# Mamba block and two local-attention layers on eight cores: q and k projected four heads at a time, laid out through DRAM

### What does this kernel compute?

```python
# a Mamba block with 64 states, then two layers (DIM 128, 8 heads of 64, windows of 64 tokens)
def rotate_half(x):
    x1, x2 = jnp.split(x, 2, axis=-1)
    return jnp.concatenate([-x2, x1], axis=-1)
...
h = shift_token(x)
q, k, v = jnp.split(h @ wqkv, 3, axis=-1)            # 512 columns each
q, k = l2norm(q) * qs, l2norm(k) * ksc
q = q * cos * scale + rotate_half(q) * sin * scale
k = k * cos / scale + rotate_half(k) * sin / scale
o = local_attention(q, k, v)                          # own window and the one before
x = x + o @ wo
h = layernorm(shift_token(x)) @ w1 + b1               # a, g = split(h)
x = x + (a * gelu(g)) @ w2 + b2
```

### What does the change do?

The columns of q and k are put in another order on the host: a group of four heads (a quad) gives two matmuls of 128 columns, one with the first halves of its four heads, one with the second halves. Both go to two banks, and the rotation combines the two banks, so there is no second projection with exchanged halves. There are 8 steps for each layer instead of 16, k before q. Each step squares two banks, makes two products over both banks on VectorE, and one addition over both on GpSimd into `rot` (four buffers). SyncE writes each `rot` buffer to the DRAM tensor `rotated` and reads it back into `kT` (one DMA) or `qbd` (four DMAs). The tables have 8 planes instead of 4 (2560 KB instead of 1280 KB for each layer), `w_rot` and its preparation are gone, some tiles share memory, and the C rows of the scan are held in two pieces that are loaded in turn.

```diff
-FFN_IN_PROJ = {0: [("norm", 1, 0)], 1: [("ag", 1, 0)], 3: [("ag", 1, 1)], 4: [("ag", 1, 2)], 6: [("w2", 1, 0)]}
-
-
-VALUES_AT = {8: (0, 1), 9: (2,), 10: (3,), 11: (4,)}
-ACT_NORM_AT = 8
-DVE_NORM_AT = {9: (0, 1), 10: (2, 3)}
-QUERY_NORMS_AT = 12
-INV_AT = {12: (0, 1), 13: (2, 3)}
-SCALED_AT = {13: (0, 1), 14: (2, 3)}
-LATE_INV_AT = {1: range(0, 4)}
-
-PREPARE_AT = range(11, 17)
+FFN_IN_PROJ = {0: [("norm", 1, 0), ("ag", 1, 0)], 1: [("ag", 1, 1)], 2: [("ag", 1, 2)], 3: [("w2", 1, 0)]}
+
+
+VALUES_AT = {4: (0, 1), 5: (2, 3), 6: (4,)}
+NORM_AT = 4
+DVE_NORM_AT = {5: (0, 1), 6: (2, 3)}
+QUERY_NORMS_AT = 7
+INV_AT = {7: (0, 1), 8: (2, 3)}
+SCALED_AT = {8: (0, 1, 2, 3)}
+LATE_INV_AT = {2: range(0, 4)}
+
+PREPARE_AT = range(5, 9)
...
+            return {"qkv": take(3 * INNER), "o": take(PAIRS * D), "1": take(2 * HID),
+                    "2": take(FB * D), "tables": take(8 * AW)}
...
+        qbd = carve(PAIRS * (NWIN + 1) * P).rearrange("p (a w h n) -> p a w h n", a=PAIRS, w=NWIN + 1, h=2)
         kT = carve3(PAIRS, AW)
         vtok = carve3(NWIN, INNER)
-        oT = carve3(PAIRS, OWN)
-        qrot = carve(4 * CW).rearrange("p (s a n) -> p s a n", s=2, a=2)
-        qcos, qsin = qrot[:, :, 0, :], qrot[:, :, 1, :]
-        qsq = carve3(SQUARES, CW)
-        ex, pT, pr = (carve3(2, BANK) for _ in range(3))
+        parts_all = carve(8 * CW)
+        parts = parts_all.rearrange("p (s t a n) -> p s t a n", s=2, t=2, a=2)
+        oT = parts_all[:, 0:PAIRS * OWN].rearrange("p (a n) -> p a n", a=PAIRS)
+        rot = carve(ROTS * 2 * CW).rearrange("p (s a n) -> p s a n", s=ROTS, a=2)
+        squares_all = carve(max(SQUARES * 2 * CW, 6 * BANK))
+        qsq = squares_all[:, 0:SQUARES * 2 * CW].rearrange("p (s a n) -> p s a n", s=SQUARES, a=2)
+        ex, pT, pr = (squares_all[:, 2 * BANK * k:2 * BANK * (k + 1)].rearrange("p (a n) -> p a n", a=2)
+                      for k in range(3))
...
+                if k >= 2:
+                    sp.wait_ge(s["hc_ok"], (k - 1) * C_PIECE)
+                sp.dma_start(C_up[:, k % 2], c_rows[states].unsqueeze(0).broadcast_to([P, C_PIECE, UPRIGHT]))\
                     .then_inc(c_in[k], 16)
...
+            def rotated_out(l, st):
+
+                n = STEPS * l + st
+                ch, j = st // BLOCKS, st % BLOCKS
+                width = CCOLS[ch][1] - CCOLS[ch][0]
+                sp.wait_ge(s["raw_ok"], n + 3)
+                sp.dma_start(rotated[l, ch, j, :, 0:width].rearrange("(p a) n -> p a n", a=2),
+                             rot[:, n % ROTS, :, 0:width]).then_inc(rot_out[n % ROTS], 16)
+
+            def rotated_in(l, st):
+
+                n = STEPS * l + st
+                ch, j = st // BLOCKS, st % BLOCKS
+                Q = j % QUADS
+                (c0, c1), q0 = CCOLS[ch], FCOLS[ch][0]
+                src = rotated[l, ch, j].rearrange("(a r) n -> r a n", a=2)
+                sp.wait_ge(rot_out[n % ROTS], 16 * (n // ROTS + 1))
+                if j < QUADS:
+                    sp.dma_start(kT[:, 2 * Q:2 * Q + 2, c0:c1], src[:, :, 0:c1 - c0]).then_inc(k_in[ch][Q], 16)
+                else:
+                    if n == QUADS:
+                        sp.wait_ge(s["qbd_ok"], 1)
+                    for a in range(2):
+                        for h in range(2):
+                            rows = slice(h * DH, (h + 1) * DH)
+                            sp.dma_start(qbd[rows, 2 * Q + a, q0 // WIN:c1 // WIN, h, :],
+                                         src[rows, a, q0 - c0:c1 - c0].rearrange("r (w n) -> r w n", n=WIN))\
+                                .then_inc(q_in[ch][Q], 16)
+
             for l in range(LAYERS):
-                sp.wait_ge(s["v_ok"], ATILES * (l + 1) + 2)
-                sp.dma_start(vtok[0:WIN, 1:NWIN:2, :], vtok[WIN:P, 0:NWIN - 1:2, :]).then_inc(s["v_moved"], 16)
-                sp.dma_start(vtok[WIN:P, 1:NWIN:2, :], vtok[0:WIN, 2:NWIN:2, :]).then_inc(s["v_moved"], 16)
...
-                col = (j // PAIRS) * INNER + (j % PAIRS) * P
                 if j == 0:
                     pe.wait_ge(s["hs_ok"], NC2 * l + ch + 1)
                 pe.wait_ge(s["halves_ok"], STEPS * l + st + 1)
-                bank = 2 * (st % 2)
-                pe.matmul(ps[:, bank, 0:c1 - c0], w_qkv[l][:, col:col + P], hs[:, c0:c1], start=True, stop=True)
-                pe.matmul(ps[:, bank + 1, 0:c1 - c0], w_rot[l][:, col:col + P], hs[:, c0:c1],
-                          start=True, stop=True).then_inc(s["qk_ps"], 1)
+                for half in range(2):
+                    col = (2 * j + half) * P
+                    mm = pe.matmul(ps[:, 2 * (st % 2) + half, 0:c1 - c0], w_qkv[l][:, col:col + P], hs[:, c0:c1],
+                                   start=True, stop=True)
+                mm.then_inc(s["qk_ps"], 1)
...
+            def norms(l, ch):
+
+                pe.wait_ge(s["sq_ok"], STEPS * l + (ch + 1) * BLOCKS + 2)
                 width = CCOLS[ch][1] - CCOLS[ch][0]
-                for hp in range(PAIRS):
-                    mm = pe.matmul(ps[hp * GRP:(hp + 1) * GRP, 4 + ch, 0:width], heads[:, kind, :],
-                                   qsq[:, (first + hp) % SQUARES, 0:width], start=(kind == 0), stop=(kind == 1),
-                                   skip_group_check=True)
+                for half in range(2):
+                    for j in range(BLOCKS):
+                        mm = pe.matmul(ps[j * GRP:(j + 1) * GRP, 4 + ch, 0:width], heads[:],
+                                       qsq[:, j, half, 0:width], start=(half == 0), stop=(half == 1),
+                                       skip_group_check=True)
                 mm.then_inc(s["ss_ps"], 1)
...
-                if (w + 1) % CWIN in (0, 1):
+                if w in (0, CWIN - 1):
                     pe.wait_ge(s["k_ok"], PAIRS * (NC2 * l + (w + 1) // CWIN + 1) + 1)
+                    for Q in range(QUADS):
+                        pe.wait_ge(q_in[(w + 1) // CWIN][Q], 64 * (l + 1))
...
-                act.activation(qsq[:, st % SQUARES, 0:width], ps[:, 2 * (st % 2), 0:width], ACT.Square).then_inc(s["sq_ok"], 1)
+                bank = 2 * (st % 2)
+                act.activation(qsq[:, st % SQUARES, :, 0:width], ps[:, bank:bank + 2, 0:width], ACT.Square)\
+                    .then_inc(s["sq_ok"], 1)
...
+                act.activation(scaled_tables(l, part), scaled_tables(l, part), ACT.Copy, scale=qv[:, l, part:part + 1])\
+                    .then_inc(weights_ok[l], 1)
...
+            def products(l, st):
+
                 ch, j = st // BLOCKS, st % BLOCKS
                 n = STEPS * l + st
-                t = 2 * (j // PAIRS)
                 c0, c1 = CCOLS[ch]
                 if st == 0:
                     dve.wait_ge(weights_ok[l], N_SCALED)
                 dve.wait_ge(s["sq_ok"], n + 3)
                 dve.wait_ge(s["raw_ok"], n + 1)
-                if second_heads(n - 1) > 0:
-                    dve.wait_ge(s["q_ok"], second_heads(n - 1))
-                dve.tensor_tensor(qrot[:, st % 2, :, 0:c1 - c0], ps[:, 2 * (st % 2):2 * (st % 2) + 2, 0:c1 - c0],
-                                  tables[l][:, t:t + 2, c0:c1], ALU.mult).then_inc(s["halves_ok"], 1)
+                bank = 2 * (st % 2)
+                both = ps[:, bank:bank + 2, 0:c1 - c0]
+                dve.tensor_tensor(parts[:, st % 2, 0, :, 0:c1 - c0], both, tables[l][:, j // QUADS, 0, :, c0:c1], ALU.mult)
+
+                dve.tensor_tensor(parts[:, st % 2, 1, ::-1, 0:c1 - c0], both, tables[l][:, j // QUADS, 1, :, c0:c1],
+                                  ALU.mult).then_inc(s["halves_ok"], 1)
...
-            def second_head(l, st):
-
-                ch, j = st // BLOCKS, st % BLOCKS
-                q0, (c0, c1) = FCOLS[ch][0], CCOLS[ch]
-                rows, win = slice(DH, P), "p (w i) -> p w i"
-                dve.wait_ge(s["qbd_ok"], 1)
-                dve.wait_ge(s["halves_ok"], STEPS * l + st + 3)
-                dve.tensor_tensor(qbd[rows, j, q0 // WIN:c1 // WIN, WIN:],
-                                  qcos[rows, st % 2, q0 - c0:c1 - c0].rearrange(win, i=WIN),
-                                  qsin[rows, st % 2, q0 - c0:c1 - c0].rearrange(win, i=WIN), ALU.add).then_inc(s["q_ok"], 1)
...
-                dve.wait_ge(s["raw_ok"], STEPS * l + ch * BLOCKS + PAIRS + hp + 3)
+                dve.wait_ge(k_in[ch][hp // 2], 16 * (l + 1))
...
-                ch, j = st // BLOCKS, st % BLOCKS
-                hp, n = j % PAIRS, STEPS * l + st
-                c0, c1 = CCOLS[ch]
+                ch, n = st // BLOCKS, STEPS * l + st
+                width = CCOLS[ch][1] - CCOLS[ch][0]
                 pool.wait_ge(s["halves_ok"], n + 3)
-                if j >= PAIRS:
-                    pool.tensor_tensor(kT[:, hp, c0:c1], qcos[:, st % 2, 0:c1 - c0], qsin[:, st % 2, 0:c1 - c0], ALU.add)\
-                        .then_inc(s["raw_ok"], 1)
-                else:
-
-                    q0, rows, win = FCOLS[ch][0], slice(0, DH), "p (w i) -> p w i"
```

(11 more changed lines are left out.)

### What does the profiler show before the change?

The page is one execution under the profiler, slowest core; times in us unless marked ns, Lnnn a source line. Parts: engine busy times, 40 slices in busy tenths (PEclk is TensorE's granted clock), DMA queues, the critical chain, the costliest instruction groups (busy, mean ns, idle before and its releaser), DMA issues. The chain is left out here.

```text
span 510.9 us, 7155 instructions; the slowest of 8 cores (506.5 to 510.9 us)
## 1 busy us (share of the span) xinstructions
PE 407.7 (80%) x2128; PEld 251.9 (49%) x2128; DVE 421.2 (82%) x759; ACT 347.2 (68%) x598; POOL 343.3 (67%) x267
## 2 busy tenths in 40 slices
PE   7898367777777777777777777788998988998985
PEld 4645334444444444444444444446556866556863
DVE  1747999999999999999999999955587856577843
ACT  2149478888888888888888888861555842535831
POOL 2240299999999999999999999951552324342310
PEclk9799569999999999999999999997998999997999
DMA  8701663443634534634335333001530000030000
GB/s 213 194 0 22 187 145 124 125 145 124 145 124 125 144 125 109 160 125 144 124 124 144 123 124 123 5 0 40 188 82 2 1 1 1 1 84 0 3 0 23
DMA packets 17032, 46.96 MB, mean 92 GB/s; under 512 B 2402, under 2 KB 5140, under 8 KB 16740
## 3 DMA queue, kind: packets, MB, share of 16 engines
q1 hardware_dynamic: 16532, 46.11, 31.0%
q0 software_dynamic: 176, 0.33, 0.4%
q10 hardware_dynamic: 288, 0.08, 0.1%
HBM read 44.11 MB, written 0.57 MB: 87 GB/s over the span
## 5 line engine op out<-in xcount | busy, mean ns | idle before, releaser
L1441 POOL TENSOR_TENSOR arena<-arena 128x836 f32<-128x836 f32 x128 | 248.0, 1958 | 29.5 <-DVE arena L1138 29.5
L1182 DVE TENSOR_TENSOR_SCAN arena<-ps,arena 128x580 f32<-128x580 f32 x128 | 181.9, 1421 | 2.4
L866 ACT ACTIVATE ps<-arena 128x1024 f32<-128x1024 f32 x128 | 143.2, 1119 | 42.4 <-DVE arena L1182 31.8
L567 PE MATMUL ps<-ident,arena 128*128 128x128 f32 x512 | 82.5, 284 | 71.1 <-DVE arena L1182 55.3
L574 PE MATMUL ps<-arena,ident 128*128 128x512 f32 x256 | 132.3, 599 | 0.7 <-ACT arena L876 0.7
L567 PEld LDWEIGHTS ps<-ident,arena 128*128 128x128 f32 x512 | 55.0, 143 | 133.7 <-DVE arena L1182 107.2
L876 ACT ACTIVATE arena<-ps,arena 128x256 f32<-128x256 f32 x256 | 104.8, 459 | 1.3 <-PE ps L567 1.2
L1173 DVE SCALAR_TENSOR_TENSOR arena<-ps,arena 128x444 f32<-128x444 f32 x128 | 76.1, 595 | 0.6 <-DVE arena L1165 0.6
L1493 POOL TENSOR_TENSOR arena<-arena 128x512 f32<-128x512 f32 x18 | 18.7, 1041 | 38.5 <-DVE arena L1308 38.5
L574 PEld LDWEIGHTS ps<-arena,ident 128*128 128x128 f32 x256 | 39.2, 193 | 1.4 <-ACT arena L876 1.4
L581 PEld LDWEIGHTS ps<-arena,ident 128*128 128x128 f32 x128 | 24.1, 188 | 31.1 <-issue 14.0
(11 more groups left out here) (196 smaller groups left out, 559.9 us busy)
## 6 DMA issues: line engine op xcount, KB each, us to landing
arena<-b_rows SPq DMA_DIRECT2D x64, 512.0 KB, 4.1
arena<-c_rows SPq DMA_DIRECT2D x8, 272.0 KB, 6.6
arena<-arena SPq DMA_DIRECT2D x4, 512.0 KB, 5.6
first_weights<-in_k_tables SPq DMA_DIRECT2D x1, 1280.0 KB
arena<-in_k_tables SPq DMA_DIRECT2D x1, 1280.0 KB
first_weights<-in_ffn_wqkv SPq DMA_DIRECT2D x1, 768.0 KB
arena<-in_ffn_wqkv SPq DMA_DIRECT2D x1, 768.0 KB
xT<-in_x SPq DMA_DIRECT2D x2, 256.0 KB, 4.6
```

The costliest lines, as they stand in the source:

```text
L567: mm = pe.transpose(bank[:, b * DI + m * P:b * DI + (m + 1) * P], hst[G % STATES][:, m, tokens], ident[:])
L866: act.activation(decay(m), steps[:, m, :], ACT.Exp, scale=A[:, m, G:G + 1]).then_inc(s["da_ok"], 1)
L1182: dve.tensor_tensor_scan(hst[G % STATES][:, m, :], decay(m)[:, WARM:], dBu[G % 3][:, m, WARM:], start[:, G % 2, m:m + 1], ALU.mult, ALU.ad ...
L1441: pool.tensor_tensor(dBu[G % 3][:, m, EARLY:], du[:, m, EARLY:], B_row[G % ROWS_B][:, EARLY:], ALU.mult)\
```

### How long did it take before?

| | value |
|---|---|
| median of 3 runs | 514.12 us (512.03 to 515.0) |
| the profiled execution | 512.97 us, span 510.9 us |
| TensorE busy | 407.7 us (80%) |
| VectorE busy | 421.2 us (82%) |
| ScalarE busy | 347.2 us (68%) |
| GpSimd busy | 343.3 us (67%) |
| HBM read, written | 44.11 MB, 0.57 MB |

### What was expected?

The prediction took the projection's step loop as nearly closed on TensorE, so its work counts. From 514.1 us it took 7 us of second-layer gain and added 5 us of first-layer loss: about 512 us, range 502 to 522 us.

### Did it help?

The edit cost 5.1% of the run time.

The kernel became slower: 539.24 us median of 10 runs, against 513.44 us for the kernel before in the same series. The ratio is 1.0507 (95% interval 1.048 to 1.0533), about 26 us. The profiled execution took 539.44 us; its slowest core has a span of 537.7 us.

A forecast was written before the change was run, and what follows sets the result against it.

The forecast's parts named there:

- TensorE's removed work is 10 us a layer on the path: Both projection stages: 16 of 32 matmuls gone per layer, about 10 us of TensorE, so projection alone ends 8 to 10 us earlier.
- The second layer gains 7 us, after 3 us of stall: Second layer: 3 us of stall expected from the trip through DRAM, leaving a net gain of about 7 us.
- The trip costs 5 to 6 us in the first layer: First layer: writes queue behind the second layer's weights; last q lands at about 401 us, needed by 395; 5 to 6 us lost.
- the 20 us from the fifth step's write to the last q read: SyncE's serial writes and reads: k steps 3.5 to 4 us, q steps 5 to 5.5 us, about 20 us in all.
- The scan does not change: Scan: should not change, because its C rows are asked for three to four states ahead.
- The strongest way to the other side: Both layers: 256-byte pieces of the q reads land slowly, SyncE's chain stretches, 521 us; slower by over 0.5% had chance 0.38.

### Why was the prediction wrong?

The forecast was 512 us with a range of 502 to 522 us, faster or no change in 62 cases of 100. The kernel took 539.24 us, 5.07% more than before.

**The main cause.** Two things of nearly equal size. The first is a wait for data on their way through DRAM: in the first layer TensorE stood 13.7 us ahead of the fifth window's scores for the last q block. SyncE issued each write, waited for it and only then went on, with two moves of v ahead of the last write. With the same DMAs issued in another order, writes as soon as their sums were there and the moves of v last, the kernel took 527.8 us instead of 539.24 us (ratio 1.0277), so this order cost about 12 us. It cost that much because the first write also lay behind the second layer's weights: with that load left out and the order kept, the kernel took 528.74 us. The second is that the halved projection work bought no time and left TensorE idle: with the whole trip left out the kernel still took 527.14 us (1.0272), 14 us more than before. Of these 14 us, filler matmuls that kept the clock up gave back about 6, and moving the feed-forward pieces of the second projection one step later gave back 4.4; about 3 are not explained. The forecast had 5 us of loss in the first layer and 7 us of gain in the second. Between the profiles the first layer lost 16.6 us and the second, with what follows it, 9.6 us.

**TensorE's removed work is 10 us a layer on the path.** The forecast took 16 of 32 projection matmuls off TensorE in each layer and let the stage end 8 to 10 us earlier. This step failed, and it carried the whole gain. In the first layer the size of the work was right: the last projection ended at 372.6 us, 9 us earlier than before. But the first scores began at 383.56 us, against 383.00 us before. In the kernel before, the norms of the first chunk, their exponent, the inverses and the query norms were done in between the last eight projection steps, and TensorE was busy with projections meanwhile. With four steps left for them they stand behind the projection: 3.9 us of waiting for VectorE's norm piece, then 7 us of small matmuls. The wait was 3.9 us too in the run without the second layer's load. In the second layer the last projection ended 29.0 us after the first began, instead of 32.3 us, and the same chain then took 11.2 us up to the first scores, instead of 1.4 us. The projection was the cover of this chain as much as a cost. That is read from the traces; no run moved the chain alone. A part of its length is that VectorE's norm piece took 1.51 us when one of GpSimd's additions ran beside it, and 0.30 us when none did. In the first layer it had none beside it, but VectorE stood 2.3 us for a sum of GpSimd's, which had waited 7.9 us for the first write to DRAM; without the trip TensorE's wait there was 5.25 us, so the trip did not make it. A TensorE that was 96% busy in that stretch (28.3 of 29.6 us) was read as a bound, and the chain of norms under it was not looked at.

**The clock.** The forecast left it out. The granted clock of the first projection fell from 0.94 to 0.79 of full speed, and that of the second from 1.00 to 0.81. After an idle stretch of 3.9 to 5.3 us the pair of inverse matmuls took 1.8 to 2.1 us; with filler matmuls in the idle stretch of the first layer it took 1.1 us, and the granted clock from the last projection to the first scores, 0.65 without them, was 0.91 from the first filler on. Nine fillers made the kernel without the trip about 6 us faster (1.0272 to 1.0150), and the kernel with the trip, the better order and the feed-forward pieces one step later 3.5 us faster (1.0225 to 1.0157, intervals that overlap). The Trainium skill, TensorE: Matmul & The Clock Gate, "What's actually happening", puts it this way round: the throttled state is the default, activity releases it, and the two clocks are 1.2 and 2.4 GHz. The 2.1 and 1.1 us agree with the two levels. The Trainium skill, TensorE: Matmul & The Clock Gate, "Seeing it yourself", warns that all-zero operands escape a limit that real data meet. The runs without the trip multiply zeros in the scores. No run here shows such a limit, as the four score matmuls of a window took 1.05 us both there and in the kernel after, but it is why the pair of runs with real data is given beside them.

**The second layer gains 7 us, after 3 us of stall.** Wrong in sign. Its projection stage took 40.1 us instead of 33.7 us. Here the trip was not to blame: the fifth window had only 0.6 us of idle ahead of it, and with the trip left out the stage took 40.7 us. One part is the uncovered chain of norms told above. Another is the feed-forward work. The feed-forward pieces of the layer before used to lie between eight projection steps, and now lie between four, with the first of its three gated blocks right behind the first step. TensorE waited 3.0 us there and 2.3 us ahead of the fifth step, and the matmuls of the first two blocks took 1.27 to 1.43 us instead of 0.70 to 0.81 us. Moving the pieces one step later gave back 3.0 us in one pair of runs and 4.4 us in another. In the first pair the two waits shrank by 1.9 us, and a pair of value matmuls behind the second wait took 1.88 us instead of 3.23 us, which makes up the rest.

**The trip costs 5 to 6 us in the first layer.** The mechanism was right: the first write queued behind the larger load, SyncE's serial order, the fifth window as the place of the wait. The size was off. The forecast had the last q block landing at 401 us; it landed at 409.8 us. The first write was answered at 372.5 us (forecast 371), so that term held. The term that did not is the 20 us from the fifth step's write to the last q read: it measured 28.2 us, from 381.63 to 409.83 us. The two k steps took 3.0 and 4.0 us, as forecast (3.5 to 4 us each); the two q steps, forecast at 5 to 5.5 us each, took 8.1 and 11.8 us. The four reads of a q step took 2.5 us to issue instead of about 2 us. A write took 2.6 to 5.6 us to be answered instead of a flat 3 (why it varied so was not isolated). And the last write took 7.2 us, behind the 1 MB of v, whose place the sum left out. The Trainium skill, DMA: Bandwidth & Descriptors, "Queues, rings and completion order", says that on each DMA engine the descriptors of one issuing engine's ring are consumed in ring order. The 12.9 us of the first write and the 7.2 us of the last agree with it. With the second layer's load left out the first write was answered about 10 us earlier, counted from the first projection, yet the chain from there to the last reads kept its length (33.5 us, against 32.8 us) and the window still waited 5.3 us (528.74 us).

**The scan does not change.** Right: the first projection began at 354.04 us instead of 353.43 us.

**The strongest way to the other side** named the small pieces of the q reads and 521 us. The side was right and the reason was not: the reads landed in 2.4 to 2.5 us in the median. It was issue order, lost cover and clock.

**What stays open.** With the trip left out, the fillers added and the feed-forward pieces one step later, the kernel took 517.26 us, a ratio of 1.006, about 3 us more than before. The second projection stage is 3.3 us longer there (37.0 us instead of 33.7 us). Whether a better interleaving of eight steps could use the freed TensorE time was not tried.

### What carries over to other kernels?

Before work is taken out of a busy engine, ask which chain of small steps on other engines runs under it: the saving counts only down to the length of that chain, and the chain must be listed step by step, not read from a busy share (96% of 29.6 us here). When data go out and come back by DMA, let the issuing engine send every write as soon as its data are there and put waits and bulk moves behind them; the better order was worth 12 us here with the same transfers. And when a TensorE stage gets emptier, read the granted clock stage by stage: here the matmuls behind the new gaps took twice their time.

### What did the runs show of the hardware?

- Nine matmuls of 512 columns that nobody reads, placed in idle gaps, made a 527 us kernel 5 to 6 us faster, with the granted clock higher behind them (0.91 instead of 0.65): a pair of 260-column matmuls took 1.14 us instead of 2.10 us.
- A 260 KB write to DRAM took 3.1 us from issue to landing in the median, a 320 KB write 3.7 us, but 12.9 us when 4.2 MB of loads had been issued ahead of it by the same engine.
- On SyncE a read of q in pieces over 64 partitions took about 0.6 us to issue and one of k over 128 partitions 0.38 us, in the median. Eight of the former (5.1 us) held up a write whose data were there.
- A norm piece of VectorE on 128x260 elements in SBUF took 0.30 us alone and 1.51 us beside a GpSimd addition of 1.65 us; another took 0.43 us alone and 1.53 us beside one. VectorE's products, which read PSUM, took 0.81 us in either case. What the two engines share was not isolated.
